# Stacked layer norms done as one scale, x loaded ahead of the key weights, rows of two token tiles turned between the last projection products

### What is the reference?

```python
x = x + xattn(layernorm(x), ctx_2048, ...)   # x: 512 tokens x 512
x = x + attn(layernorm(x), ...)
x = x + ffn(layernorm(x), ...)

def xattn(h, cond, ...):
    ln_out = _ln(h, ln_w, ln_b)              # a second norm on the normed x, then * w + b
    q, qx, k, v = fp8_linear(ln_out, ...)    # four projections of quantised ln_out
    kx, vx = split(cond @ w_kv_x.T)          # keys and values of the context
    core, xout = gqa(q, k, v), gqa(qx, kx, vx)
    return quantise(concat(core, xout)) @ wproj.T * scale

def attn(x, ...):                            # x is already normed; its own residual is x
    xn = norm(x) * gamma + beta              # again a second norm
    h = xn @ W1.T
    pair = relu(h_i - h_j + b1); sim = relu(pair @ W2.T + b2) @ W3.T + b3
    ...                                      # top 6 of each row, attention over them, Wout
    return x + out
```

### What does the change do?

Two norms on end are done with one scale: with the variance v of x, the second norm's variance is v / (v + eps), so both together multiply by (v (1 + eps) + eps^2) ^ -0.5. At the start only one pass over x is left, x is loaded before the key weights, three fills of constants move from VectorE to GpSimd, a first ScalarE instruction is placed ahead of the wait for the constants, the four turned banks no longer share two, and ScalarE moves the turned x after five context pieces instead of eight. At the end the rows to be turned are scaled from the residual sum at once, the singly normed rows that the residual needs are made apart, and tiles 0 and 1 are turned and multiplied with W1 between the last products of tiles 2 and 3.

```diff
+        self.ACT.wait_ge(self.half_set, 1)
+        self.ACT.activation(self.warm[:], self.minus_half[:, 0:1], ACTF.Copy)
...
-    def vector(self, k, src, dst):
-        self.vector_stats(k, src)
-        self.vector_apply(k, src, dst)
-
-    def vector_stats(self, k, src):
+    def vector_stats(self, src):
         V = self.c.DVE
         for t in range(4):
             V.bn_stats(self.stats[:, t, :], src[:, t, :]).then_inc(self.stat_done, 1)
-            V.wait_ge(self.stat_done, 4 * k + t + 1)
+            V.wait_ge(self.stat_done, t + 1)
             V.bn_aggr(self.mv[:, t, :], self.stats[:, t, :]).then_inc(self.mv_done, 1)
 
-    def vector_apply(self, k, src, dst):
+    def vector_apply(self, src, dst):
         V = self.c.DVE
-        V.wait_ge(self.rstd_done, k + 1)
+        V.wait_ge(self.rstd_done, 1)
         for t in range(4):
             V.tensor_scalar(dst[:, t, :], src[:, t, :], self.mv[:, t, 0:1], self.rstd[:, t:t + 1],
                             ALU.subtract, ALU.mult).then_inc(self.out_done, 1)
 
-    def gpsimd(self, k):
+    def gpsimd(self):
         G = self.c.POOL
-        G.wait_ge(self.mv_done, 4 * k + 4)
-        G.tensor_scalar(self.ve[:], self.mv[:, :, 1], EPS, None, ALU.add).then_inc(self.ve_done, 1)
-        G.wait_ge(self.ve_done, k + 1)
+        G.wait_ge(self.mv_done, 4)
+        G.tensor_scalar(self.ve[:], self.mv[:, :, 1], 1.0 + EPS, EPS * EPS, ALU.mult, ALU.add).then_inc(self.ve_done, 1)
+        G.wait_ge(self.ve_done, 1)
         G.tensor_tensor(self.rstd[:], self.ve[:], self.c.minus_half[:, 0:4], ALU.pow).then_inc(self.rstd_done, 1)
...
-    def tensor(self, k, src, banks):
+    def tensor(self, src, banks):
         PE = self.c.PE
         for c in range(4):
-            after(PE, self.moved, 4 * k + c - 1)
             for t in range(4):
-                mm = PE.transpose(banks[c % 2][:, t * P:(t + 1) * P], src[:, t, c * P:(c + 1) * P], self.c.ident[:])
+                mm = PE.transpose(banks[c][:, t * P:(t + 1) * P], src[:, t, c * P:(c + 1) * P], self.c.ident[:])
             mm.then_inc(self.turned, 1)
 
-    def scalar(self, k, dst, banks, scale=None, shift=None):
+    def scalar(self, dst, banks, scale, shift):
         A = self.c.ACT
         for c in range(4):
-            A.wait_ge(self.turned, 4 * k + c + 1)
-            if scale is None:
-                A.activation(dst[:, c, :], banks[c % 2], ACTF.Copy).then_inc(self.moved, 1)
-            else:
-                A.activation(dst[:, c, :], banks[c % 2], ACTF.Identity, scale=self.c.col(scale, c),
-                             bias=self.c.col(shift, c)).then_inc(self.moved, 1)
+            A.wait_ge(self.turned, c + 1)
+            A.activation(dst[:, c, :], banks[c], ACTF.Identity, scale=self.c.col(scale, c),
+                         bias=self.c.col(shift, c)).then_inc(self.moved, 1)
...
-            PE.wait_ge(norm.out_done, 8)
-            feat.tensor(0, x_sb, mm_ps)
+            PE.wait_ge(norm.out_done, 4)
+            feat.tensor(x_sb, mm_ps)
...
-            V.memset(ones[:], 1.0).then_inc(set_up, 1)
-            V.memset(sq[:], 1.0).then_inc(set_up, 1)
-            V.memset(ssq_sb[:], 1.0).then_inc(set_up, 1)
+            V.wait_ge(x_in, 16)
+            norm.vector_stats(x_sb)
+            x.mean_wk(0)
...
-            x.mean_wk(0)
-            V.wait_ge(x_in, 16)
-            norm.vector_stats(0, x_sb)
             x.low(0, 0)
-            norm.vector_apply(0, x_sb, x1)
+            norm.vector_apply(x_sb, x_sb)
             V.wait_ge(row_spread, 1)
             V.tensor_copy(q_wb[:], ssq_ps[:, 0:P + 1]).then_inc(row_kept, 1)
-            V.wait_ge(norm.out_done, 4)
-            norm.vector_stats(1, x1)
             x.low(0, 1)
             x.low(0, 2)
-            norm.vector_apply(1, x1, x_sb)
             x.mean_wk(1)
...
-            for k in range(8):
+            for k in range(RING):
                 x.high(0, k)
-            feat.scalar(0, lnT, mm_ps, "ln_w", "ln_b")
...
+            feat.scalar(lnT, mm_ps, "ln_w", "ln_b")
+            for k in range(RING, 8):
+                x.high(0, k)
...
+            G.memset(ones[:], 1.0).then_inc(set_up, 1)
+            G.memset(sq[:], 1.0).then_inc(set_up, 1)
+            G.memset(ssq_sb[:], 1.0).then_inc(set_up, 1)
+            norm.gpsimd()
             x.split_wk(0)
-            norm.gpsimd(0)
-            norm.gpsimd(1)
...
+            SP.dma_start(x_sb[:], dram["x"].rearrange("(t p) e -> p t e", p=P)).then_inc(x_in, 16)
             x.load_wk(0)
-            SP.dma_start(x_sb[:], dram["x"].rearrange("(t p) e -> p t e", p=P)).then_inc(x_in, 16)
...
+class TwiceNorm(TileNorm):
+
+
+
+    def __init__(self, core, tag):
+        super().__init__(core, tag)
+        self.both_done, self.twice_done = core.sem(f"both_{tag}"), core.sem(f"twice_{tag}")
+
+    def place(self, stack):
+        super().place(stack)
+        core, tag = self.c, self.tag
+        self.we, self.both = core.sb(stack, f"twe_{tag}", [P, 4]), core.sb(stack, f"tboth_{tag}", [P, 4])
+
+    def vector_apply_twice(self, t, src, dst):
+        V = self.c.DVE
+        V.wait_ge(self.both_done, 2 * t + 2)
+        V.tensor_scalar(dst[:, t, :], src[:, t, :], self.mv[:, t, 0:1], self.both[:, t:t + 1],
+                        ALU.subtract, ALU.mult).then_inc(self.twice_done, 1)
+
+    def gpsimd(self, t):
+        G = self.c.POOL
+        G.wait_ge(self.mv_done, t + 1)
+        G.tensor_scalar(self.we[:, t:t + 1], self.mv[:, t, 1:2], 1.0 + EPS, EPS * EPS, ALU.mult,
+                        ALU.add).then_inc(self.both_done, 1)
+        G.wait_ge(self.both_done, 2 * t + 1)
+        G.tensor_tensor(self.both[:, t:t + 1], self.we[:, t:t + 1], self.c.minus_half[:, 0:1], ALU.pow).then_inc(self.both_done, 1)
+        super().gpsimd(t)
...
-        self.norm1.vector_stats(t, self.x2)
-
-    def middle(self, t):
-        self.norm1.vector_apply(t, self.x2, self.xln)
-        self.c.DVE.wait_ge(self.norm1.out_done, t + 1)
-        self.norm2.vector_stats(t, self.xln)
-
-    def end(self, t):
-        self.norm2.vector_apply(t, self.xln, self.y)
+        self.norm.vector_stats(t, self.x2)
+
+    def rows(self, t):
+        self.norm.vector_apply_twice(t, self.x2, self.y)
+
+    def kept_rows(self, t):
+        self.norm.vector_apply(t, self.x2, self.xln)
...
-            for t in range(3):
-                turn_rows(t)
-                hidden(t)
+            proj, sums = tail.proj, tail.sums
+            PE.wait_ge(proj.cat_in[3], 16 * 2)
+            PE.wait_ge(proj.low_done, 8)
+            for t in range(2):
+                proj.products(6, t, sums[t])
+                proj.products(7, t, sums[t])
+            turn_rows(0)
+            proj.products(6, 2, sums[2])
+            hidden(0)
+            proj.products(7, 2, sums[2])
+            turn_rows(1)
+            proj.products(6, 3, sums[3])
+            hidden(1)
+            proj.products(7, 3, sums[3])
+            turn_rows(2)
+            hidden(2)
...
-            tail.residual(0)
             for t in range(3):
-                tail.middle(t)
-                tail.residual(t + 1)
-                tail.end(t)
+                tail.residual(t)
+                tail.rows(t)
+                tail.kept_rows(t)
             first_layer(0)
+            tail.residual(3)
             first_layer(1)
-            tail.middle(3)
+            tail.rows(3)
             first_layer(2)
-            tail.end(3)
+            tail.kept_rows(3)
...
-            tail.norm1.gpsimd(0)
+            tail.norm.gpsimd(0)
             G.memset(w3b[:], 0.0).then_inc(zeroed, 1)
             G.memset(sim2[:], -BIG).then_inc(zeroed, 1)
             G.memset(mask[:], 0.0).then_inc(zeroed, 1)
             G.memset(one_row[:], 1.0).then_inc(zeroed, 1)
-            for t in range(4):
-                tail.norm2.gpsimd(t)
-                if t < 3:
-                    tail.norm1.gpsimd(t + 1)
+            for t in range(1, 4):
+                tail.norm.gpsimd(t)
```

More of the change, by code:

```diff
@@ L51, in __init__ @@
         self.minus_half = self.sb(stack, "minus_half", [P, 16])
+        self.warm = self.sb(stack, "warm", [P, 1])
         self.row_term = self.sb(stack, "row_term", [P, 2])
@@ L375, in attend @@
             with ExitStack() as early:
-                x_sb, x1 = core.sb(early, "x_a", [P, 4, 512]), core.sb(early, "x1_a", [P, 4, 512])
+                x_sb = core.sb(early, "x_a", [P, 4, 512])
             w_hi = [w_hi0, core.sb(inner, "w_hi1", [P, 4, 512], F32R)]
@@ L380, in attend @@
             norm.place(inner, "a")
-        proj = Projection(core, tail.acc_done)
+        proj = tail.proj = Projection(core, tail.acc_done)
         with ExitStack() as late:
@@ L744, in tensor @@
                     proj.products(k, t, acc[t])
-            PE.wait_ge(proj.cat_in[3], 16 * 2)
-            PE.wait_ge(proj.low_done, 8)
-            for t in range(4):
-                proj.products(6, t, acc[t])
-                proj.products(7, t, acc[t])
         def vector():
@@ L960, in vector @@
```

(13 more changed lines are left out.)

### Where does the old version spend its time?

The page is one execution under the profiler, slowest core; times in us unless marked ns, Lnnn a source line. Parts: engine busy times, 40 slices in busy tenths (PEclk is TensorE's granted clock), DMA queues, the critical chain, the costliest instruction groups (busy, mean ns, idle before and its releaser), DMA issues.

```text
span 1993.1 us, 30876 instructions
## 1 busy us (share of the span) xinstructions
PE 1889.0 (95%) x10129; PEld 1604.4 (80%) x10129; DVE 1120.5 (56%) x2990; ACT 955.9 (48%) x1957; POOL 629.3 (32%) x739
## 2 busy tenths in 40 slices
PE   3999999999999999999999999999999999998879
PEld 3778888788888888888888888888888888776257
DVE  6575556544654465446654665566556654446853
ACT  4564445444554456445544554455445544334711
POOL 3233553322232223233333333333333332302010
PEclk8999999999999999999999999999999999999969
DMA  6675445343544354435443544354435432465020
GB/s 200 200 248 164 135 121 164 112 131 111 173 147 139 112 175 150 128 111 175 150 139 111 175 151 138 111 176 150 138 111 175 151 111 79 150 222 187 3 85 22
DMA packets 225825, 280.67 MB, mean 141 GB/s; under 512 B 60346, under 2 KB 131259, under 8 KB 225667
## 3 DMA queue, kind: packets, MB, share of 16 engines
q1 hardware_dynamic: 215170, 277.84, 44.5%
q10 hardware_dynamic: 8448, 0.43, 0.2%
q0 software_dynamic: 2048, 0.43, 0.1%
HBM read 238.85 MB, written 39.22 MB: 140 GB/s over the span
## 4 chain that ended last, share of the span: by engine, by line
PE 81%; ACT 4%; DVE 4%; DMA 3%; issue 2%; SPq 0%; ACTq 0%; POOL 0%; DVEq 0%; POOLq 0%
PE u_ps L591 9%; PE u_ps L592 9%; PE u_ps L593 8%; PE kx_ps L508 8%; PE kx_ps L510 8%; PE kx_ps L512 8%; PE t_ps L576 5%; PE sc_ps L562 3%; PE sc_ps L563 2%; PE sc_ps L564 2%; PE ssq_ps L527 2%; DMA stage<-in_ctx_n 2%; PE t_ps L617 2%; PE t_ps L600 1%; ACT prob L1210 1%
## 5 line engine op out<-in xcount | busy, mean ns | idle before, releaser
L508 PE MATMUL kx_ps<-ctxT_hi,wk_hi 128*128 128x400 f32 (+1 forms) x1024 | 365.8, 357 | 16.6 <-DVE ctxT_lo L295 15.3
L510 PE MATMUL kx_ps<-ctxT_lo,wk_hi 128*128 128x400 f32 (+1 forms) x1024 | 355.9, 348 | 0.0
L512 PE MATMUL kx_ps<-ctxT_hi,wk_lo 128*128 128x400 f32 (+1 forms) x1024 | 354.8, 347 | 0.0
L591 PE MATMUL u_ps<-ctxN_hi,pt_hi 128*128 128x512 f32 (+1 forms) x832 | 342.1, 411 | 9.7 <-DVE pt_lo L829 9.7
L592 PE MATMUL u_ps<-ctxN_lo,pt_hi 128*128 128x512 f32 (+1 forms) x832 | 331.4, 398 | 0.0
L593 PE MATMUL u_ps<-ctxN_hi,pt_lo 128*128 128x512 f32 (+1 forms) x832 | 329.7, 396 | 0.0
L829 DVE TENSOR_TENSOR pt_lo<-t_ps,pt_hi 128x512 fp32r<-128x512 f32 (+1 forms) x256 | 144.4, 587 | 251.0 <-ACT pt_hi L1088 251.0
L1057 ACT ACTIVATE kx_hi<-kx_ps 128x400 fp32r<-128x400 f32 (+1 forms) x256 | 129.0, 504 | 318.2 <-PE kx_ps L512 314.9
L1088 ACT ACTIVATE pt_hi<-t_ps 128x512 fp32r<-128x512 f32 (+1 forms) x256 | 125.5, 522 | 264.1 <-PE t_ps L576 264.1
L756 DVE TENSOR_TENSOR kx_lo<-kx_ps,kx_hi 128x400 fp32r<-128x400 f32 (+1 forms) x256 | 146.8, 573 | 184.7 <-ACT sq L1059 184.2
L811 DVE CUSTOM_DVE_ANT_0 prob<-sc_ps,rstd_bc 128x400 f32<-128x400 f32 (+2 forms) x256 | 136.5, 571 | 144.0 <-PE sc_ps L564 144.0
(11 more groups left out here) (265 smaller groups left out, 3495.8 us busy)
## 6 DMA issues: line engine op xcount, KB each, us to landing
rstd_bc<-scratch_rstd SPq DMA_DIRECT2D x64, 804.0 KB, 6.0
stage<-in_ctx_t SPq DMA_DIRECT2D x96, 267.0 KB, 4.7
stage<-in_ctx_n SPq DMA_DIRECT2D x96, 256.0 KB, 6.1
wk_hi<-scratch_wk_s SPq DMA_DIRECT2D x56, 256.0 KB, 3.2
wk_lo<-scratch_wk_s SPq DMA_DIRECT2D x56, 256.0 KB, 3.9
wv_hi<-scratch_wv_s SPq DMA_DIRECT2D x56, 256.0 KB, 4.8
wv_lo<-scratch_wv_s SPq DMA_DIRECT2D x56, 256.0 KB, 5.6
scratch_own_rows<-out_sb SPq DMA_DIRECT2D x32, 256.0 KB, 2.9
```

The source lines that it names most:

```text
L508: PE.matmul(kx_ps[:, j % 2, 0:w], wk_hi[:, g % 2, i, :], ctxT_hi[:, i, c0:c0 + w], start=(i == 0), stop=False)
L510: PE.matmul(kx_ps[:, j % 2, 0:w], wk_hi[:, g % 2, i, :], ctxT_lo[:, i, c0:c0 + w], start=False, stop=False)
L512: mm = PE.matmul(kx_ps[:, j % 2, 0:w], wk_lo[:, g % 2, i, :], ctxT_hi[:, i, c0:c0 + w], start=False, stop=(i == C - 1))
L591: PE.matmul(u_ps[:], pt_hi[0:w, t % 2, cols], ctxN_hi[0:w, y, :], start=(y == 0), stop=False)
```

### How long did it take before?

| | |
|---|---|
| median of three runs | 1990.21 us |
| profiled execution | 1994.44 us (span 1993.1 us) |
| TensorE (PE) busy | 1889.0 us, 95% of the span |
| VectorE (DVE) busy | 1120.5 us, 56% |
| ScalarE (ACT) busy | 955.9 us, 48% |
| GpSimd (POOL) busy | 629.3 us, 32% |
| share of TensorE in the chain that ended last | 81% |

### Did it help?

About level: a run takes 0.32% less time than it did.

The changed kernel takes 1984.88 us (median of 9 runs, 1978.43 to 1988.30) against 1990.81 us of the kernel before (9 runs, 1987.88 to 1996.62): a ratio of 0.9968 with a 95% interval of 0.9958 to 0.9979, about 6.4 us faster (4.2 to 8.4). That is half of the 13 us that were forecast, and within 0.5%.

The account below looks back on a forecast made before the run. At both ends TensorE waits for a chain through VectorE, ScalarE and GpSimd; between them it is busy almost throughout. From 1990.2 us, 8 for the start and 5 for the tail leave 1977; it predicted 1978, range 1972 to 1985.

Parts of the forecast that it names:

- TensorE waits for VectorE's chain at the start: Start: TensorE waits for a chain in which VectorE is late; the key products wait 9.3 us at 42.79.
- the second norm is worth some 8 us of it: Start: first normalisation of x ends at 16.2 us, transposes begin at 24.57 after a second pass: 8.3 us.
- 8 us for the whole start: Start: one scale saves some 7 us, x first perhaps 1, against about 2 us of waiting; counted as 8 us.
- a wait for the second key weights: Start: VectorE will wait about 2 us for these weights, which are requested only after two low halves.
- 5 us for the tail: Tail: with two tiles handled inside the products, ScalarE's long rectifying stretch starts at 1828.6 to 1829.5, not 1834.5: 5 us.
- the forecast 3.3: Tail: turning and multiplying two tiles puts about 3.3 us on TensorE ahead of the last product, ending near 1824.8.
- the step behind it: Tail, third tile after the last product: 0.6 us to turn, 1.5 to move, 1.1 for its product, 0.6 to move.
- the kept rows (the singly normed rows) are off the path: Tail: the kept rows cost VectorE 0.55 us a tile, off the path.
- what is saved at the ends stays saved: Between the ends TensorE is busy almost throughout, so savings at the start and tail should last to the end.

### Why the forecast had the direction and half of the size

- **The main cause of the measured 6.4 us (0.32%)** is the start: the removed second norm brought TensorE's late key products, which wait for the last low halves of the context from VectorE, forward by 4.6 to 5.5 us in four traces, and with the start of the change alone the kernel went from 1992.09 to 1987.60 us. The tail added the rest: with the tail alone it took 1989.44 us. By their ratios to the kernel before (0.9977 and 0.9989) the two alone make 4.6 + 2.2 = 6.8 us, and both together 7.4 us (0.9963) in the same series.
- **That TensorE waits for VectorE's chain at the start, and that the second norm is worth some 8 us of it:** right where it was read. The transposes of x moved from 24.57 to 16.02 us, by 8.55.
- **8 us for the whole start: the term that failed.** The forecast took some 7 us for the second norm and 1 us for loading x early, less 2 us for a wait for the second key weights (measured: 2.61). That makes 6; the other 2 would have to come from the fills of constants that move to GpSimd, to which it gave no price. Early x and the fills together brought VectorE's first scaling forward by 1.28 us (14.32 to 13.04). What it put at nothing, without a reason, is where GpSimd's work would fall. Before, GpSimd split the first key weights from 8.17 to 12.49 us, beside the statistics of x, which kept their 0.66 us; the second split fell mostly into a stretch in which VectorE waited. The change puts the first split behind GpSimd's power operation of the norm, at 12.39 to 17.93, and the second at 21.88 to 27.32, so that both run beside VectorE's scalings, subtractions and rounding. Those (four scalings, two and then five subtractions, the first rounding) took 2.93, 2.41, 4.46 and 1.51 us; with GpSimd's two splits cut to 16 of 128 columns (one execution) they took 1.91, 1.33, 3.47 and 0.43. The late key products then came at 33.86 us, 8.9 us earlier than before the change, in place of 37.31 to 38.21: GpSimd's work beside VectorE's, with the later request for the second key weights (17.95 us, when the first split ended, in place of 16.15), cost 3.5 to 4.4 us.
- **Who slows whom:** the subtractions and scalings of VectorE grew beside GpSimd, its statistics didn't (0.66 us each way). The Trainium skill, page "SBUF — State Buffer", section "Who interferes with whom", states that VectorE's second SBUF port pair is shared with GpSimd, that a VectorE instruction with two SBUF inputs contends with a GpSimd instruction that reads SBUF, that a scaling in a two-port mode does as well, and that one with a single SBUF input outside those modes doesn't. These traces agree: two subtractions, with two inputs each, took 2.41 us beside the split and 1.33 without it, and the statistics of a tile, with one input, 0.66 to 0.70 throughout. In which mode the scalings ran, no trace shows.
- **5 us for the tail: mis-sized, about 3.3 us in the traces** (3.1 to 3.5 in five) and 2.2 us (0.4 to 4.0) in the time of the tail alone. The last product came 2.7 us later, counted from the first finished tile of the projection, near the forecast 3.3. What failed was the step behind it, that the third tile would be moved, multiplied and moved on at once, so that ScalarE's long rectifying stretch begins 3.8 to 4.7 us after the tile's turning; it began 6.87 us after (1810.70 to 1817.57). ScalarE moved the tile 2.87 us after the turning began and not 0.6, behind the rectifying of the first pairs, and its product ran 2.00 us (granted clock 0.54 from 1815 to 1818 us) in place of 1.1. Before the change the third tile's product took 2.08 us too; the 1.1 was the first tile's. Yet ScalarE's order is not the main brake: with the rows moved first, the first paired results came only 0.56 us earlier, and the pairs behind them no earlier, because VectorE's pairs, which share the engine with the fourth tile's norm, then made ScalarE wait 0.28 and 1.07 us.
- **That the kept rows (the singly normed rows) are off the path, at 0.55 us a tile:** the price was right, the place was not. The third tile's took 0.55 us after a wait of 0.45 for GpSimd, right ahead of the first pairs in VectorE's order, and ScalarE waited 1.90 us for those pairs. From the end of the rows to be turned (1809.31) to the first pairs (1810.22) that is up to 0.9 us, an estimate from these rows; no run moved the kept rows.
- **That what is saved at the ends stays saved:** borne out for the most part. The start alone and the tail alone make 6.8 us, the two together 6.4 and 7.4 in two series, and the shifts of the two waits 8.0 to 9.0. The 1 to 2 us between shifts and times are open. Against the one trace of the kernel before, four of the six other traces lost 1.3 to 1.6 us between the pairs and the feed-forward, the one with the old tail among them, so the tail's edit does not account for that. The mean granted clock fell from 0.9835 (21 runs) to 0.9822 (9) and 0.9818 (5); whether that accounts for them was not tried.
- **The range** of 1972 to 1985 just held the 1984.88, but the forecast itself, 1978, was 7 us low, and the chance of 0.66 stood on a gain over 0.5%; the measured 0.32% had 0.32.

### What carries over to other kernels?

When work is taken out of one engine's chain, lay the other engines' rows over the new, shorter chain: here GpSimd's splits slid from beside statistics that don't mind it to beside subtractions and scalings that do, and gave back 3.5 to 4.4 us. Follow an early gain to the last wait of the stage (37.31, not 16.02), for that one sets the end. And before two traces are subtracted, look at the granted clock in stretches that the change doesn't touch: 7.6 of the 16 us between the two profiled executions, before and after, arose there.

### What did the runs show that was not expected?

VectorE's operations grow to 1.3 to 3.5 times their length beside GpSimd's splits (3.47 to 4.46 us, 0.43 to 1.51), or stay as they are, by kind. In the timeline of the kernel before, a statistic beside GpSimd's split, and subtractions while GpSimd worked on four columns only:

```profile
8.17 0.25 POOL L314 TENSOR_SCALAR wk_less<-wk_mean 128x4 f32<-128x4 f32 x1 [7.34 <-DVE wk_mean L307]
...
9.55 0.66 DVE L129 BATCH_NORM_STATS2 stats_a<-x_a 128x6 f32<-128x512 f32 x1
9.63 1.51 POOL L321 TENSOR_SCALAR wk_hi<-wk_raw 128x512 fp32r<-128x512 f32 x1
...
19.55 1.31 DVE L295 TENSOR_TENSOR ctxT_lo<-stage,ctxT_hi 128x534 fp32r<-128x534 f32 x2
...
25.04 3.20 DVE L295 TENSOR_TENSOR ctxT_lo<-stage,ctxT_hi 128x534 fp32r<-128x534 f32 x5
...
25.20 3.12 POOL L314 TENSOR_SCALAR wk_less<-wk_mean 128x4 f32<-128x4 f32 x1 [1.86 <-DVE wk_mean L307]
```

GpSimd pays too: the same half of the key weights took 1.51 us beside the statistics and 1.87 us beside the scalings. And it can be the one that loses, as far as its spans, which are rough, can tell: before the change its operation on four columns took 3.12 us beside five subtractions, where the same operation took 0.25 us alone, while the subtractions kept their pace (3.20 us; 4.46 beside the split of the changed kernel).

The same wait of 1.7 us near 830 us was followed by the lower clock in one execution (0.83 over that stretch) and not in the other (1.00). Single executions of the changed kernel spread over 10 us, the slower ones mostly with the lower mean clock (0.980 at 1988.30 us, 0.985 at 1978.43).
